# TensorE's order inside a quad, first pass of a graph kernel: products of the next quad and sums of the old one

**Profile.** One profiled execution on the slowest core, in us unless ns is written; L12 is line 12 of the kernel. 1 busy time (PEld: TensorE's weight loads), 2 busy tenths in 40 slices (PEclk: granted clock), 3 DMA queues, 4 the chain that ended last, 5 costly groups with the idle time before them and its releaser, 6 DMA issues. The chain is left out here.

```text
span 3502.6 us, 61828 instructions
## 1 busy us (share of the span) xinstructions
PE 2541.4 (73%) x13376; PEld 1955.1 (56%) x13377; DVE 2528.1 (72%) x6096; ACT 1147.2 (33%) x3924; POOL 1852.9 (53%) x1845
## 2 busy tenths in 40 slices
PE   5889688888888888886368856666767666666253
PEld 3556466666666666665334435666666556665242
DVE  6333488888888888887555546777777777777568
ACT  1423254554554554553035521111111111111105
POOL 1000377777777777772000037777777777777002
PEclk8878799999999999998579978887888888888555
DMA  5245676666666666664100123333333333334301
GB/s 101 42 129 160 178 202 195 193 187 187 186 186 187 187 187 187 186 191 98 31 9 23 29 70 83 81 83 81 79 78 79 80 79 79 79 84 59 57 0 37
DMA packets 264683, 389.63 MB, mean 111 GB/s; under 512 B 80619, under 2 KB 179246, under 8 KB 260800
## 3 DMA queue, kind: packets, MB, share of 16 engines
q0 software_dynamic: 87584, 242.80, 27.1%
q1 hardware_dynamic: 164140, 138.87, 16.2%
q10 hardware_dynamic: 12788, 6.19, 0.7%
HBM read 346.60 MB, written 41.01 MB: 111 GB/s over the span
## 5 line engine op out<-in xcount | busy, mean ns | idle before, releaser
L1802 POOL DMA_INDIRECT pair<-d_table,e_idx x896 | 897.7, 1002 | 728.6 <-ACT e_idx L1925 455.9
L1090 POOL DMA_INDIRECT pair<-d_table,e_idx x896 | 897.6, 1002 | 317.0 <-issue 255.0
L1976 PE MATMUL e_p_x<-pair,iden 128*128 128x264 f32 x896 | 345.5, 473 | 238.9 <-DVE e_oht L1829 115.0
L1944 ACT COPY pair<-e_p_r 122x264 f32<-122x264 f32 x448 | 168.0, 379 | 871.1 <-PE e_p_r L2002 854.2
L2002 PE MATMUL e_p_r<-pair,e_oh 128*122 128x132 f32 x1792 | 289.7, 312 | 147.6 <-DVE pair L1858 147.4
L1284 PE MATMUL e_p_t<-e_wbd,e_feat 128*128 128x512 f32 x448 | 244.0, 626 | 191.1 <-DVEq L1154 163.4
L1978 PEld LDWEIGHTS e_p_x<-big,e_oht 128*128 128x128 f32 x1792 | 330.9, 228 | 47.2
L2002 PEld LDWEIGHTS e_p_r<-pair,e_oh 128*122 128x122 f32 x1792 | 254.0, 211 | 175.0 <-issue 150.9
L1978 PE MATMUL e_p_x<-big,e_oht 128*128 x1792 | 327.5, 313 | 0.0
L1976 PEld LDWEIGHTS e_p_x<-pair,iden 128*128 128x128 f32 x896 | 166.6, 231 | 261.1 <-issue 137.9
L1288 PEld LDWEIGHTS e_p_q<-big,e_oht 128*128 128x128 f32 x1792 | 236.2, 192 | 107.7 <-issue 107.7
(11 more groups left out here) (363 smaller groups left out, 4428.8 us busy)
## 6 DMA issues: line engine op xcount, KB each, us to landing
pair<-d_table,e_idx POOLq DMA_INDIRECT x1792
e_node<-d_node SPq DMA_DIRECT2D x112, 240.0 KB
e_node<-d_node SPq DMA_DIRECT2D x28, 960.0 KB
d_table<-tab_kmv SPq DMA_DIRECT2D x54, 360.0 KB, 4.1
e_feat<-in_edge_attr SPq DMA_DIRECT2D x896, 16.0 KB
e_gate<-d_gate SPq DMA_DIRECT2D x448, 8.1 KB
d_decay<-pair SPq DMA_DIRECT2D x7, 512.0 KB, 4.1
e_decay<-d_decay SPq DMA_DIRECT2D x56, 64.0 KB
```

Source lines behind the costliest of these rows:

```text
L1090: nc.gpsimd.indirect_dma_start(rows[:, c % RQ0 * QS + t, 0:3 * D], None, k.d_table0, bass.IndirectOffsetOnAxis(ap=idx[c // LQ0 % 3][:, c % ...
L1802: nc.gpsimd.indirect_dma_start(rows[:, r, :], None, k.d_table1, bass.IndirectOffsetOnAxis(ap=idx[c // LQ % 2][:, c % LQ * QS + t:c % LQ * ...
L1976: M(x[:, 2 * h:2 * h + 2, 0:W], k.iden[:, :], rows[:, r + 2 * h:r + 2 * h + 2, :], start=True, stop=False)
```

**Old kernel.**

| What | Value |
|---|---|
| Median time | 3490.65 us |
| Profiled execution, its own time | 3504.38 us |
| Its span | 3502.6 us |
| PE busy | 2541.4 us (73%) |
| VectorE busy | 2528.1 us (72%) |
| ScalarE busy | 1147.2 us (33%) |
| GpSimd busy | 1852.9 us (53%) |
| Granted TensorE clock, mean | 0.864 |
| Gathers of the first pass, L1090 | 896 (four for each quad), 1002 ns each |
| Its p_t L1284, p_q L1288, p_m L1294 and L1296 | lines of the products in the trace |
| Its sums L1308, copies L1242, adds L1134 | lines of the sums' path in the trace |

**Computes.**

```python
q_dst = Q[dst] + rel_q[edge_type]
k_src = K[src] + rel_k[edge_type] + (time_emb @ Wt + bt)   # 8 heads of 16
euclid = sum(q_dst * k_src, axis=-1) / sqrt(DH)
man_dist = norm(m[src] - m[dst])
logits = alpha * euclid + (1 - alpha) * hyp                # hyp from man_dist, decay
ex = exp(logits - seg_max[dst])
denom = segment_sum(ex, dst)
agg = segment_sum(v_src * (ex / denom[dst])[..., None], dst)
```

**Modification.** In `emit`, TensorE's turn c issues `edge(c+1)` ahead of the sums of quad c-8, and no longer behind them. The waits of each part go along with it; no other engine's program changes, and the same arithmetic is done.

```diff
                 def emit(i, c):
                     w = c - LAG0 - 1
+                    if live(i, c + 1):
+                        edge(i, c + 1)
                     if live(i, w):
                         pe.wait_ge(scaled, nth0(i, w + 1))
                         for h in range(2):
...
                             last.then_inc(sums, 1)
-                    if live(i, c + 1):
-                        edge(i, c + 1)
                     if c % LQ0 == 0 and live(i, c - LQ0):
```

**Effect.** The edit cost 5.9% of the run time.

The changed kernel took 3697.27 us, the median of eight runs (3690.54 to 3704.06), against 3488.67 us of the kernel before, also in eight runs (3481.99 to 3504.61). The ratio is 1.0593 (95% interval 1.0572 to 1.0613): it is slower by 208.6 us. The profiled execution has a span of 3688.6 us.

A forecast was written before the change was run, and what follows sets the result against it. The prediction took a closed loop through three engines to bound the first pass: 224 quads times 0.85 us give 190 us, so 3680 us. With a quarter of a clock fall to 3840 us counted in, it forecast 3715 us, range 3640 to 3830.

The forecast's parts named there:

- who sets the pace before: First pass: VectorE sets the pace, TensorE just behind, busy 262 and 257 of 300 us; 5.45 us a quad.
- the length of the loop: First pass, loop through three engines: 6.3 us a quad against 5.45, 190 us over 224 quads, giving 3680 us.
- the term for the clock: First pass: TensorE's clock may fall to 0.84, the quad taking 7.0 us, 3840 us in all; a quarter counted.
- The strongest way to the other side: First pass: sums' copies end before VectorE's old turn does, pace stays 5.45 us, time 3490 us; chance within 0.5%: 0.03.

**Why the prediction was right, and where it was off.**

**The cause.** With the sums of the old quad behind the next quad's products, each turn (the work of all engines for one quad) holds a closed loop of waits: VectorE's multiply releases the next products, the sums come 3.58 us after those start, ScalarE copies the sums, VectorE's first add waits for both copies, and its multiply stands behind that add. The loop is 6.34 us long, longer than the 5.47 us that VectorE needs on average for a turn by itself. So nearly every turn of the changed kernel lasts 6.34 us, and the pass, from its first multiply to its last, took 1398.2 us and not 1203.0 us. These 195.2 us are nearly all of the measured 208.6 us (3697.27 against 3488.67 us). Where the other 13 us lie is not shown; single runs of the kernel before differ by 23 us (3481.99 to 3504.61 us).

**That this loop is the cause was shown by moving the sums alone.** The next quad's products are the time term p_t, the destination's Q (p_q) and the difference of the points (p_m). With the sums still behind p_t and p_q but ahead of p_m, the loop is 4.58 us long, about as long as VectorE's shortest turns (4.57 us), and the kernel took 1.0009 times the time before (0.9993 to 1.0025). One product later (loop 5.45 us) it took 1.0162 times, in the middle of p_m (5.88 us) 1.0297 times, and behind everything 1.0593 times. The mean turn went 5.45, 5.69, 5.94, 6.35 us. In each turn a delay of the sums costs nothing up to the length that VectorE needs for that turn, and its full amount beyond it.

**Right: who sets the pace before.** The prediction said VectorE, with TensorE just behind. Before, the turns lasted 4.57 to 6.24 us, as VectorE's program in them varies, and the sums ran in time in which TensorE had to wait for the multiply anyway. The waits of the kernel before, 450 to 1500 us (engine, line, releaser: us in total, times, longest), have TensorE waiting for VectorE, and among VectorE's there is none for TensorE:

```profile
PE e_p_t L1284 <- DVEq L1154: 147.7, 140, 1.6
...
DVE pair L1145 <- issue: 78.5, 48, 2.1
```

VectorE's longest stalls, the second line, are its own: in one turn of four it loads block numbers, and each of these stalls is 1.6 us long on average.

**Right: the length of the loop.** The prediction built it from durations of the old trace: 6.3 us. The changed trace has 3.58 us from p_t to the sums (as forecast), 1.50 us to the end of the copies (1.55), 0.16 us to the add (estimated as 0.07), 0.22 us to the multiply (0.21), and 0.88 us from there to p_t (0.88): 6.34 us. So 190 us were forecast for the loop alone, and the pass grew by 195.2 us.

**Off: the term for the clock.** The prediction said that TensorE, less busy, might fall to a granted clock of 0.84, as in the second pass, and that a turn would then last 7.0 us; it put in a quarter of that and so came to 3715 us. (Its working is loose here: a quarter of the 160 us between its 3680 and its 3840 us gives 3720, and a clock of 0.84 stretches TensorE's part by 19%, not by a sixth.) The fall did not happen, so this term measured nothing. TensorE was busy for 223.55 of 300 us, 75%, and its granted clock was 1.00 in that stretch and in every other between 405 and 1800 us. The mean busy share was the wrong thing to carry from one pass to the other: in the changed first pass TensorE idles for 1.6 to 1.7 us in nearly every turn, and the clock stays up. Without this term the forecast is 3680 us, 17 us under the measured median; with it 18 us over. That the stated figure is as near as the one without the term is luck. The range, 3640 to 3830 us, held the measured time, but its upper part stood on the clock alone.

**The strongest way to the other side** was that the copies would be there before VectorE wants them. They were not: VectorE's adds waited 165.5 us for the copies over the pass, and had no such wait before.

**The gathers were not a cause.** They waited 296.4 us for the sums in the changed kernel, since a buffer is freed by the sums that now come later. But when the old kernel's gathers were made to wait for the sums of one quad later, a whole turn, they started 5.9 us later after those that freed their buffer, and the time was 1.0013 times the old one (0.9993 to 1.0034). Their wait is the slower pace seen from another engine.

**Two attempts to open the loop on VectorE's side did not bring the time back.** With the adds a whole turn later, the multiply came 4.57 us after the one before where it could, but ScalarE's squares, root and spreading stood behind the late copies, VectorE waited 64.0 and 56.6 us for them, and the kernel took 3738.11 us (1.0679 times the time before). VectorE also stood still for up to 5.4 us in each round of its rolled loop, and the clock fell in places; how the loss is shared among these was not taken apart. With the first add waiting for one copy of the two, the usual turn fell from 6.34 to 6.01 us, by about the length of a copy, but VectorE stood still for some 5 us once in twelve turns, and the kernel took 3705.76 us (1.0584 times).

**What to carry to other kernels.**

When two blocks of an in-order engine swap places, walk the waits once around: from what the delayed block feeds, through each engine's program order, back to what releases the block now in front. If that closes within one turn, each turn becomes the longer of this loop and what it was before, and the steps of the loop can be read from the old trace. Compare it with the turns one by one and not with their mean: short turns are held first. A big idle figure on another engine (here 296 us at the gathers) is no cause until delaying that engine alone costs something. And for an experiment, move work on the engine that has room: an edit of the pacing engine's program can add costs of its own.

**What the runs showed of the hardware.**

In these traces the granted clock of TensorE did not go by the mean busy share. With pauses of 1.6 to 1.7 us in nearly every turn it stayed at 1.00 (2.4 GHz) at 75% busy, where the second pass of the kernel before had 0.84 at 72%. After the one pause of 4.67 us it was 0.50 (1.2 GHz) for a while, as these windows of the run with the first add waiting for one copy show (stretch, us, then busy us and count of PE, PEld, DVE, ACT, POOL, then clock, DMA share, GB/s):

```profile
1000.00:1007.00 7.00, 5.77 (x36) 4.28 (x35) 4.86 (x12) 2.42 (x13) 5.11 (x5) 1.00 0.60 162
...
1013.00:1017.00 4.00, 3.85 (x11) 2.82 (x12) 3.49 (x11) 0.00 (x0) 1.04 (x1) 0.50 0.38 109
...
1018.00:1022.00 4.00, 2.73 (x19) 2.14 (x18) 1.56 (x4) 1.56 (x9) 0.94 (x1) 1.00 0.01 3
```

The turn behind the pause took 8.30 us, not 6.01: its sums started 5.93 us after its p_t, not 3.58. So the pause was paid for a second time. The page "TensorE: Matmul & The Clock Gate" of the Trainium skill, Part 1, says that the throttled state is the default and that activity releases it; these rows agree, as the clock is back at 1.00 after a stretch in which TensorE was busy for 3.85 of 4.00 us.

A long pause is not the only thing that lowers it. In the second pass of the kernel before TensorE was busy for 4.14 of the 6.00 us from 2220 to 2226 us at a clock of 1.00, and its longest pause was the 1.36 us that ended at 2226.13 us; from 2227 to 2229 us the clock was 0.50. Why that was enough there, and pauses of 1.6 to 1.7 us were not in the first pass, is not shown.

Another such fact is the cost of jumping back in VectorE's rolled loop. In the changed kernel one round has 383 recorded instructions, and 800 us brought 2 packets of instructions. With 395 (the first add waiting for one copy) there were 53, and with 384 (the adds a turn later) 51, and at each jump back VectorE stood still for up to 5.4 us, where its longest stall was 2.1 us in the kernel before. Which length or place of a loop is still free of this is not shown. That one such stall, with the slow turn behind it, hid a gain of 0.33 us in each of the usual turns is why an edit's own turns are read beside its total.
